# V weights in four loads and four passes; the gate of block 0 ahead of V of chunks 6 and 7

### What is the reference?

```python
xn = layernorm(x)
q, k = phi(xn @ W_Q.T), phi(xn @ W_K.T)        # phi(u) = elu(u) + 1, 8 heads of 64
v    = xn @ W_V.T
S_t  = g * S_{t-1} + k_t v_t^T                  # g = sigmoid(decay_log), one for each head
z_t  = g * z_{t-1} + k_t
o_t  = (S_t^T q_t) / (z_t . q_t + 1e-6)
gate = sigmoid(xn @ W_g.T + b_g)
attn = (o * gate) @ W_O.T
ffn  = xn @ W_lin.T + b_lin + (top-2 of 8 experts, each of rank 4)
out  = x + attn + ffn
```

### What does the change do?

V's weights come in four loads of two parts each, and GpSimd issues them once x0 has landed, where it waited for x1. V of chunks 0 to 3 runs in four passes of two parts, and the transpose of chunk 3 stands inside the first pass. On TensorE the second pass of K comes ahead of the transposes of chunks 6 and 7; the gate of block 0 follows these transposes, then the logits (`tgp`), then V of chunks 6 and 7 in the banks L0 and L1. ScalarE evicts V of chunk 5 ahead of the layer norm of chunk 6, and V of chunks 6 and 7 behind the gate's tanh; `e8exp(0)` goes behind `xn(8)`. VectorE evicts the transposes of chunks 6 and 7 behind the four `phi` of K.

```diff
 def kproj(c):
-    if c == 0:
-        TE.wait_ge(ac_g, 2)
-    else:
-        TE.wait_ge(ac_g, c + 4)
+    TE.wait_ge(ac_g, c + 4)
...
 def right_pair(lo):
     if lo == 0:
-        TE.wait_ge(ac_g, 4)
+        TE.wait_ge(ac_v, 8)
...
 # pool_program
-        GP.wait_ge(d_x[1], 16)
-        wload_half(wv_sb, wv_d, 0, d_wv)
-        wload_half(wv_sb, wv_d, 1, d_wv)
+        GP.wait_ge(d_x[0], 16)
+        for i in range(4):
+            o = 2 * FH * i
+            GP.dma_start(wv_sb[:, o : o + 2 * FH], wv_d[:, o : o + 2 * FH]).then_inc(d_wv[i], 16)
...
 # pe_program
         TE.wait_ge(dv_xev, 2)
-        xtr(3)
         TE.wait_ge(d_wv[0], 16)
         for c in range(4):
+            if c == 3:
+                xtr(3)
             TE.wait_ge(dv_xev, c + 1)
-            vproj(c, ring4[c], 0, 4)
-        TE.wait_ge(d_wv[1], 16)
-        for c in range(4):
-            vproj(c, ring4[c], 4, 8)
+            vproj(c, ring4[c], 0, 2)
+        for i in range(1, 4):
+            TE.wait_ge(d_wv[i], 16)
+            for c in range(4):
+                vproj(c, ring4[c], 2 * i, 2 * i + 2)
...
             fproj(wk_sb, 0, m, ring4[(m + 2) % 4], pe_k, 0, 4)
+        TE.wait_ge(d_wk[1], 16)
+        for m in range(4):
+            fproj(wk_sb, 0, m, ring4[(m + 2) % 4], pe_k, 4, 8)
         xtr(6)
         TE.wait_ge(dv_xev, 6)
         xtr(7)
-        TE.wait_ge(d_wk[1], 16)
+        TE.wait_ge(d_wg[0], 16)
         for m in range(4):
-            fproj(wk_sb, 0, m, ring4[(m + 2) % 4], pe_k, 4, 8)
+            TE.wait_ge(dv_k, m + 1)
+            fproj(wg_sb, 0, m, ring4[(m + 2) % 4], pe_g, 0, 4)
+        TE.wait_ge(d_wg[1], 16)
+        for m in range(4):
+            fproj(wg_sb, 0, m, ring4[(m + 2) % 4], pe_g, 4, 8)
+        TE.wait_ge(dv_xev, 7)
+        TE.wait_ge(d_lg, 16)
+        tgp(0)
         for c in (6, 7):
             TE.wait_ge(dv_xev, c + 1)
-            TE.wait_ge(dv_k, c - 5)
-            vproj(c, ring4[c - 4])
-        TE.wait_ge(d_lg, 16)
-        tgp(0)
-        (the gate of block 0 in two passes, in ring4[m])
+            TE.wait_ge(ac_g, c - 5)
+            vproj(c, L[c - 6])
...
 # dve_program
         qt(0)
+        for m in range(4):
+            phi(4 + m, ring4[(m + 2) % 4], fm(kfm, 0)[:, 512 * m : 512 * m + 512], dv_k)
         xev_v(6)
         xev_v(7)
-        for m in range(4):
-            phi(4 + m, ring4[(m + 2) % 4], fm(kfm, 0)[:, 512 * m : 512 * m + 512], dv_k)
         stats(8)
...
 # act_program
         vev(4, ring4[0])
+        vev(5, ring4[1])
         xn(6)
-        vev(5, ring4[1])
         xn(7)
         for m in range(4):
             SE.wait_ge(pe_k, m + 1)
             eexp(4 + m, ring4[(m + 2) % 4])
-        vev(6, ring4[2])
-        vev(7, ring4[3])
+        for m in range(4):
+            tanhg(0, m, ring4[(m + 2) % 4])
+        xn(8)
         e8exp(0)
-        xn(8)
-        for m in range(4):
-            tanhg(0, m, ring4[m])
+        vev(6, L[0])
+        vev(7, L[1])
         xn(9)
```

More of the change, by code:

```diff
@@ L131, in build_core @@
     d_lg = sem("d_lg")
-    d_wv, d_wq, d_wk, d_wg = ([sem("d_wva"), sem("d_wvb")], [sem("d_wqa"), sem("d_wqb")],
+    d_wv, d_wq, d_wk, d_wg = ([sem(f"d_wv{i}") for i in range(4)], [sem("d_wqa"), sem("d_wqb")],
                               [sem("d_wka"), sem("d_wkb")], [sem("d_wga"), sem("d_wgb")])
@@ L488, in pe_program @@
         xtr(7)
-        TE.wait_ge(d_wk[1], 16)
+        TE.wait_ge(d_wg[0], 16)
         for m in range(4):
-            fproj(wk_sb, 0, m, ring4[(m + 2) % 4], pe_k, 4, 8)
+            TE.wait_ge(dv_k, m + 1)
[6 more added lines that the diff above has]
+        tgp(0)
         for c in (6, 7):
             TE.wait_ge(dv_xev, c + 1)
-            TE.wait_ge(dv_k, c - 5)
-            vproj(c, ring4[c - 4])
-        TE.wait_ge(d_lg, 16)
-        tgp(0)
-        TE.wait_ge(d_wg[0], 16)
-        for m in range(4):
[L500 to L505, removed]
-        for m in range(4):
-            fproj(wg_sb, 0, m, ring4[m], pe_g, 4, 8)
+            TE.wait_ge(ac_g, c - 5)
+            vproj(c, L[c - 6])
         for c in range(NCH):
@@ L526, in pe_program @@
                 if c == 0:
-                    TE.wait_ge(ac_g, 1)
+                    TE.wait_ge(ac_g, 3)
                 elif c <= 8:
```

### Where does the old version spend its time?

One profiled execution on the slowest core, in us unless ns is written; L12 is line 12 of the kernel. 1 busy time (PEld: TensorE's weight loads), 2 busy tenths in 40 slices (PEclk: granted clock), 3 DMA queues, 4 the chain that ended last, 5 costly groups with the idle time before them and its releaser, 6 DMA issues.

```text
span 265.7 us, 5407 instructions; the slowest of 8 cores (264.3 to 265.7 us)
## 1 busy us (share of the span) xinstructions
PE 240.7 (91%) x1768; PEld 122.5 (46%) x1768; DVE 163.2 (61%) x425; ACT 79.9 (30%) x132; POOL 60.6 (23%) x97
## 2 busy tenths in 40 slices
PE   0349996999789999999999999999999999999994
PEld 0224443545344555454545555455545555545441
DVE  5467394775856668566564656557556686677522
ACT  2556836557354322424333023111111201000000
POOL 0783000030415401414050302012303030333000
PEclk9999999999999999999999999999999999999999
DMA  7999999999992012030404022122222223342123
GB/s 182 229 165 242 243 167 257 185 180 207 291 328 85 0 79 83 36 125 0 160 2 149 12 81 79 79 83 80 79 81 81 81 78 111 130 155 96 71 121 116
DMA packets 9327, 33.25 MB, mean 125 GB/s; under 512 B 1426, under 2 KB 1746, under 8 KB 9044
## 3 DMA queue, kind: packets, MB, share of 16 engines
q1 hardware_dynamic: 6692, 22.27, 24.2%
q0 software_dynamic: 2608, 10.64, 20.9%
HBM read 32.00 MB, written 8.39 MB: 152 GB/s over the span
## 4 chain that ended last, share of the span: by engine, by line
PE 80%; DVE 6%; issue 4%; ACT 4%; DMA 3%; SPq 0%; DVEq 0%; ACTq 0%
PE PJ L339 25%; PE L L361 17%; PE L L405 8%; PE PJ L332 6%; PE PJ L361 4%; DMA x_sb<-x 3%; PE L L332 3%; PE T L310 2%; PE SY L353 2%; PE L L339 2%; PE PJ L405 2%; ACT xn_tm L822 2%; PE T L346 2%; PE SY L377 1%; DVE bn L593 1%
## 5 line engine op out<-in xcount | busy, mean ns | idle before, releaser
L361 PE MATMUL L<-wlin_sb,xnfm 128*128 128x512 bf16 x208 | 49.2, 379 | 0.0
L297 POOL TENSOR_SCALAR S_blk<-S_sb,small_s 128x260 bf16<-128x260 f32 x30 | 28.8, 973 | 85.6 <-DVE S_sb L777 85.6
L361 PEld LDWEIGHTS L<-wlin_sb,xnfm 128*128 128x128 bf16 x208 | 19.9, 98 | 23.2 <-issue 0.8
L846 ACT ACTIVATE e_sb<-PJ 128x512 bf16<-128x512 f32 x28 | 16.5, 593 | 41.8 <-PE PJ L339 40.6
L339 PE MATMUL PJ<-xnfm,wk_sb 128*128 128x512 bf16 x112 | 26.7, 380 | 1.5 <-ACT vtm L834 1.5
L610 DVE TENSOR_SCALAR e_sb<-e_sb 128x512 bf16<-128x512 bf16 x32 | 9.5, 296 | 28.9 <-ACT e_sb L846 28.9
L822 ACT ACTIVATE xn_tm<-x_sb,nmr,rstd 128x1024 bf16<-128x1024 f32 x16 | 19.9, 1241 | 23.8 <-POOL nmr L254 22.2
L405 PE MATMUL L<-wo_sb,ygfm 128*128 128x512 bf16 x104 | 26.7, 379 | 0.0
L339 PE MATMUL PJ<-xnfm,wq_sb 128*128 128x512 bf16 x112 | 26.6, 380 | 0.0
L339 PE MATMUL PJ<-xnfm,wg_sb 128*128 128x512 bf16 x112 | 26.5, 379 | 0.0
L310 PE MATMUL T<-ident_s,xn_tm 128*128 128x128 bf16 x128 | 11.4, 241 | 16.1 <-ACT xn_tm L822 16.1
(11 more groups left out here) (115 smaller groups left out, 350.0 us busy)
## 6 DMA issues: line engine op xcount, KB each, us to landing
ro_sb<-x SPq DMA_DIRECT2D x16, 512.0 KB, 4.3
out<-ro_sb SPq DMA_DIRECT2D x15, 512.0 KB, 2.8
x_sb<-x SPq DMA_DIRECT2D x10, 512.0 KB, 9.7
x_sb<-x POOLq DMA_DIRECT2D x6, 512.0 KB, 20.5
wlin_sb<-wlin POOLq DMA_DIRECT2D x1, 2048.0 KB, 40.2
wv_sb<-wv POOLq DMA_DIRECT2D x2, 512.0 KB, 9.1
wq_sb<-wq POOLq DMA_DIRECT2D x2, 512.0 KB, 16.0
wk_sb<-wk POOLq DMA_DIRECT2D x2, 512.0 KB, 24.2
```

Of the source, the lines that this page charges most:

```text
L297: GP.tensor_scalar(S_blk[:, :].rearrange("p (q w) -> p q w", q=4)[:, :, 65 * e : 65 * e + 65], S_sb[:, :].rearrange("p (q w) -> p q w", q= ...
L361: TE.matmul(lb(c, n)[:, :], xnk(k, c), wlin_sb[:, D * k + 512 * n : D * k + 512 * n + 512], start=False, stop=False)
L846: SE.activation(e_sb[:, 512 * (n % 2) : 512 * (n % 2) + 512], bank[:, :], AF.Exp).then_inc(ac_e, 1)
```

### How long did it take before?

| | before |
|---|---|
| median of the runs | 267.54 us |
| profiled execution, its own time | 266.71 us |
| its span on the slowest core | 265.7 us |
| spans of the 8 cores | 264.3 to 265.7 us |
| TensorE matmuls, busy | 240.7 us (91%) |
| VectorE, busy | 163.2 us (61%) |
| ScalarE, busy | 79.9 us (30%) |
| GpSimd, busy | 60.6 us (23%) |
| chain that ended last | PE 80%, DVE 6%, issue 4%, ACT 4%, DMA 3% |

### What happened to the run time?

Run time stayed within half a per cent, down by 0.42%.

The change makes the kernel faster by a little: 265.93 us (median of 12 runs, 264.92 to 266.91) against 267.21 us for the kernel before (12 runs beside it). The ratio is 0.9958 with a 95% interval of 0.9941 to 0.9974, which is 0.7 to 1.6 us less.

The account below looks back on a forecast made before the run. The prediction took TensorE to set the order, without a gap from about 18 to 41 us. It summed 2.44 - 0.5 - 0.8, about 1.1 us gained, to 266.4 us, range 264.9 to 267.7 us.

Parts of the forecast that it names:

- The two waits go, 2.44 us: TensorE ahead of the loop: waits of 1.54 us before K's matmuls and 0.90 us before chunk 7's transpose go, saving 2.44 us.
- The gate waits 0.5 us for K's banks: Gate's first pass on TensorE: it follows K's exponentials and VectorE's two operations, which adds a wait of 0.5 us.
- What is saved ahead of the loop stays: The loop begins about 1.9 us earlier, and that stays, since everything behind it runs on TensorE.
- The start loses 0.8 us because V's traffic delays x2 and x3: Kernel start: V's loads, issued some 3.5 us earlier, share the DMA engines with x2 and x3; an estimated 0.8 us loss.
- Starting V's matmuls early is worth little, since ScalarE evicts V only behind the masks: Kernel start: early V matmuls gain little, as ScalarE evicts V only from 25.14 us, behind the masks.
- The way to a slower kernel: V's traffic holds x2 and x3 back by 3 us or more: Kernel start: such a delay shifts the chain through masks and evictions, giving 268.3 us; chance of slower by over 0.2%: 0.11.

### Why was the prediction right, and where it was not?

The main cause of the measured outcome is the new order of K's second pass, the gate and the evictions, which takes two waits, marked 1.54 and 0.90 us, out of TensorE's work ahead of the loop. With that part alone the kernel took 264.65 us against 266.87 us, a ratio of 0.9916. The start of the change, early V loads and four passes with the transpose of chunk 3 inside the first, gives about 1.0 us of that back: alone it took 268.06 us against 266.87 us, a ratio of 1.0036. The whole has 0.9958.

**The two waits go, 2.44 us.** Right in its mechanism, and 0.3 us too small. Before, TensorE waited 1.54 us for the eviction of chunk 5's V and 0.90 us for chunk 7's transpose; after, neither wait is there. The second half of the argument mattered more than the first: K's second pass has to fill the time in which chunks 6 and 7 are normalised. With the eviction alone moved ahead, the time did not change (267.0 us against 266.87 us), since the idle time gathered in front of chunk 7's transpose, 1.76 us, and behind it the granted clock fell on three of the eight cores, to 0.58 to 0.63. The size: an idle mark counts from the end of the last matmul. A matmul of 128x512 lasts 0.379 us in the trace, but the next one of a row starts 0.216 us behind its start, so a mark leaves out some of the lost time. Counted from start to start the two places cost 1.7 and 1.1 us before, together 2.8 us.

**The gate waits 0.5 us for K's banks.** The mechanism is right, the size somewhat high. Its matmuls took 7.30 us from 46.86 to 54.16 us on the slowest core, where they took 6.91 us before, so 0.4 us. Net of this, and of 0.05 us at the transposes, the stretch from Q's start to the loop went from 32.97 us or more to 30.69 us or less with this part alone. That is 2.3 us, against the 1.9 us forecast, and most of the difference is the size of the waits.

**What is saved ahead of the loop stays.** Right within 0.2 us: on the slowest core chunk 0 waits 0.46 us for VectorE's masked scores, which arrive later because the logits now stand behind the gate, and part of this comes back as a shorter wait for the state (0.70 us against 1.17 us). From chunk 1 on the two timelines run in parallel: chunk 1 to chunk 2 takes 11.29 us in both.

**The start loses 0.8 us because V's traffic delays x2 and x3.** This is the step that failed; that its number came close to the 1.0 us measured is luck. x2 and x3 were not delayed: their statistics start at 10.3 and 12.7 us in the median of the cores, 10.2 and 12.6 us before. V's loads were issued 2.5 us earlier in that median (5.8 us against 8.3 us), not the 3.5 us forecast. With the loads early and in four, but chunk 3's transpose put back ahead of V, the kernel took 264.89 us (ratio 0.9926), so the loads cost little or nothing. What costs is TensorE's order. Chunk 3's transpose inside the first pass leaves TensorE idle for 0.94 us until its eviction is done. Six cores are at full pace by the time V goes on behind this gap; the two that are not reach it only at 22.9 and 23.9 us, 8.3 and 8.4 us after V's first matmul. With that gap filled by the second pass of chunks 0 to 2, and the transpose left where the change puts it, the kernel took 264.28 us against 267.24 us (ratio 0.9891), and no core took longer than 6.0 us from V's first matmul to full pace. On the slowest core of the change V started at 15.55 us, 3.5 us earlier than on the slowest core before, and Q 0.7 us later (27.58 us against 26.89 us). Filled and unfilled lie 0.67% apart by their ratios, some 1.8 us; how much of that is the idle time itself, how much the half pace behind it, and how much the masks, which start 0.4 us earlier with the gap filled, the runs do not separate. The traces of the change are those of its fastest execution, so that the late cores of the slower ones are late for the same reason is likely, and not shown.

**Starting V's matmuls early is worth little, since ScalarE evicts V only behind the masks.** The conclusion is right: V starts 2.3 us earlier in the median of the cores (15.9 us against 18.1 us), Q at 26.4 us against 26.5 us, and chunk 4's transpose at 30.15 us against 29.95 us. The reason holds on six of the eight cores, where the first eviction follows the masks, which chunk 3's later transpose moved from 23.3 to 24.4 us. On the two others V itself is late. With the gap filled V is done before its evictions on seven cores, and there Q waits 0.5 to 1.0 us for ScalarE. With the evictions put ahead of the masks the ratio was 0.997, no better than 0.9958; on its slowest core ScalarE stood idle for 3.16 us for V.

**The way to a slower kernel: V's traffic holds x2 and x3 back by 3 us or more.** Did not happen. The real risk lay in a place that the prediction did not look at: the pace of TensorE in its first microseconds of work.

So the sum of 1.1 us met the measured 1.1 to 1.3 us (by the ratio and by the medians) with one term wrong in kind, and the net gain of the later part 0.4 us too small.

### What carries over to other kernels?

Moving an eviction ahead only moved the wait here, unless there is work to put where the wait was: find that work first, here the second pass of K. While TensorE's matmuls are still at half pace, this case speaks against starting it early on a piece of work that then has to stop for another engine: give it a stretch it can run through, or fill the stop with another chunk's work. When all cores have to finish, compare the stretches on every core: with the change the slowest core ends 1.5 us behind the median core (264.9 us against 263.4 us, medians over 12 runs), with the kernel before 0.8 to 1.2 us on the two chips of the experiments, and with the gap filled 0.5 us. And look at where the profiled execution lies among the runs before you read a spread from it.

### What did the runs show of the hardware?

TensorE begins at half pace and turns to full pace at a time that differs from core to core in one execution. With the change, 128x512 matmuls in a row start 0.43 us apart at first, which is 1.2 columns a nanosecond and so the level of 1.2 GHz, and 0.216 us apart later, the level of 2.4 GHz. Cores 3 and 4 started V at 15.55 and 15.60 us. Here is core 4; core 3 stands in the fence of the result:

```profile
17.26 1.03 PE L333 MATMUL L<-wv_sb,xnfm 128*128 128x512 bf16 x2
18.11 0.62 PE L311 MATMUL T<-ident_s,xn_tm 128*128 128x128 bf16 x8
19.68 0.59 PE L333 MATMUL L<-wv_sb,xnfm 128*128 128x512 bf16 x2 [0.94 <-DVE xnfm L602]
20.11 1.02 PE L333 MATMUL PJ<-wv_sb,xnfm 128*128 128x512 bf16 x4
```

Core 4 turned at about 18.1 us, ahead of the gap, and started Q at 25.34 us; core 3 was at half pace until about 24 us and started Q at 27.58 us, with the same program and the same gap. The Trainium skill, "TensorE: Matmul & The Clock Gate", Part 1, says that the array's default state is the throttled one, that activity releases it, and that the moment varies because the chip's observation runs freely beside the kernel. These traces agree in kind: the pace starts low and the moment varies. They do not agree in size: the section gives plus or minus 500 ns from run to run, and here the moments of two cores of one execution lie up to 5.8 us apart. And a short idle stretch can put the moment off: of 24 cores with the gap of 0.94 us inside the slow stretch, 19 were at full pace behind it and five took 7.7 to 8.5 us from V's first matmul; of 40 cores without it none took longer than 6.0 us. The reason inside the chip these numbers do not show.

The granted clock of a stretch does not show this. It reads 1.00 between 10 and 26 us on core 3, where the matmuls start 0.43 us apart too (columns: stretch; busy us and number for PE, PEld, DVE, ACT, POOL; granted clock, DMA share, GB/s):

```profile
14.00:18.00 4.00, 3.40 (x14) 1.65 (x15) 1.70 (x4) 2.42 (x5) 4.00 (x8) 1.00 1.08 149
18.00:22.00 4.00, 3.06 (x14) 1.51 (x13) 1.54 (x6) 0.98 (x5) 0.05 (x1) 1.00 0.97 201
```

A later fall it does show, as the 0.58 behind the gap of 1.76 us when one eviction alone was moved. That gap, with 0.22 us and eight transposes ahead of it, went with a fall to the lower level on three of eight cores and with none on five. At the start of a kernel the pace has to be read from the matmuls themselves (631 ns each against 379 ns).
